# Clears in pieces, earlier index spreads and weights, a fill of zeros and a new order of the last steps in a recommender tower

### What is the reference?

```python
# sizes of tables: 12500, 125000, 1000, 1250, 12500, 12500, 1000, ...
e = jnp.stack([tbl_0[ids[:, 0]], tbl_1[ids[:, 1]], ..., tbl_25[ids[:, 25]]], axis=1)   # (512, 26, 128)
all_emb = jnp.concatenate([r_bottom_output[:, None, :], e], axis=1)                    # (512, 27, 128)
gram = jnp.einsum('bfd,bgd->bfg', all_emb, all_emb)
z = gram[:, _TRIU_I, _TRIU_J]                                                          # (512, 351)
h = jnp.concatenate([z, r_bottom_output], axis=1)                                      # (512, 479)
h = jnp.maximum(h @ W_top1 + b_top1, 0.0)                                              # 512 wide
h = jnp.maximum(h @ W_top2 + b_top2, 0.0)                                              # 256 wide
y = h @ W_top3
```

### What was edited?

The clears become four pieces each, put between the one-hots of tables 3 to 8. The 13 warming matmuls are split, 4 before the first two index spreads and 9 behind. The weights no longer wait for the last one-hot. 20 matmuls of zeros (f0) stand before the second gram. q23, q32, c1, a20 and a21 come earlier in the order, and the last tile's first and second layers (z1, z2) come before layer 2 and layer 3 of the tile before it (b2, c2).

```diff
--- before.py
+++ after.py
@@ -39,7 +39,8 @@
 IDBS = 3
 SPLITS = 3
 AHEAD = 2
-WARM = 13
+WARM = (4, 9)
+FILL = 20
 ONEHOT_TABLES = [f for f in range(NTAB) if VOCAB[f] == TROWS][:ONEHOT]
 GATHER_TABLES = [f for f in range(NTAB) if f not in ONEHOT_TABLES]
 
@@ -109,19 +110,23 @@
 
 ORDER = """
     o0 o1 q00 o2 q01 o3 q02 o4 r0 q03 o5 q10 o6 q11 o7 q12 o8 q13 o9
-    q20 g0 q21 q22 g1 a00 a01 a02 a03 q23 g2 b0 a10 a11 a12 a13 c0 q30 q31 b1
-    q32 q33 g3 a20 a21 a22 a23 c1 b2 c2
+    q20 g0 q21 q22 f0 g1 q23 a00 a01 a02 a03 g2 b0 a10 a11 a12 a13 c0 q30 q31 q32 b1 c1
+    a20 q33 a21 g3 a22 a23 z1 b2 z2 c2
 """
 
 
 def plan():
 
     steps = []
-    names = {"o": "onehot", "r": "bottom", "q": "quad", "g": "gram", "a": "layer1", "b": "layer2", "c": "layer3"}
+    names = {"o": "onehot", "r": "bottom", "q": "quad", "g": "gram", "a": "layer1", "b": "layer2", "c": "layer3", "f": "fill"}
+    ends = {"z1": "last_layer1", "z2": "last_layer2"}
     for word in ORDER.split():
+        if word in ends:
+            steps.append((ends[word], LAST, 0))
+            continue
         step = names[word[0]]
         steps.append((step, 0, int(word[1:])) if step == "onehot" else (step, int(word[1]), int(word[2:] or 0)))
-    return steps + [("last_layer1", LAST, 0), ("last_layer2", LAST, 0), ("last_layer3", LAST, 0)]
+    return steps + [("last_layer3", LAST, 0)]
 
 
 STEPS = plan()
@@ -285,7 +290,6 @@
                 load_table(sp, k)
                 if k == RAWS - 1:
                     sp.dma_start(bot[:], bottom.rearrange("(p t) d -> p t d", t=TILES)).then_inc(s_bottom, 16)
-            sp.wait_ge(s_turn, turn("onehot", 0, ONEHOT - 1))
             sp.dma_start(w1p[:], w1_pairs).then_inc(s_w1, 16)
             sp.dma_start(w1b[:], w1_bottom).then_inc(s_w1, 16)
             sp.dma_start(b1s[:], b1).then_inc(s_w1, 16)
@@ -367,7 +371,7 @@
             def gram(t):
                 wait_turns(pe, max(last_turn(t), FIRST_FILL - 1))
                 if t == 0:
-                    pe.wait_ge(s_pad, 1)
+                    pe.wait_ge(s_pad, TILES)
                 else:
                     pe.wait_ge(s_pairD, moved(DVE_SAMPLES, t))
                     pe.wait_ge(s_pairA, moved(ACT_SAMPLES, t))
@@ -425,9 +429,12 @@
                 last.then_inc(s_ymm, 1)
 
 
+            def fill(bank, times):
+                for _ in range(times):
+                    nc.tensor.matmul(bank.rearrange("p n b -> p (n b)"), zeros[:, 0:P], zeros[:], start=True, stop=True)
+
             pe.wait_ge(s_zeros, 1)
-            for _ in range(WARM):
-                nc.tensor.matmul(h1_ps[:, :, :].rearrange("p n b -> p (n b)"), zeros[:, 0:P], zeros[:], start=True, stop=True)
+            fill(work_ps[:, 0], WARM[0])
 
             def spread_ids(k):
                 if k >= 2:
@@ -438,6 +445,7 @@
             pe.wait_ge(s_idval, 1)
             for k in range(AHEAD):
                 spread_ids(k)
+            fill(work_ps[:, 0], WARM[1])
             pe.wait_ge(s_ident, 1)
             for step, t, i in STEPS:
                 if step == "bottom":
@@ -450,6 +458,8 @@
                     turn_quad(turn(step, t, i), t, i)
                 if step == "gram":
                     gram(t)
+                if step == "fill":
+                    fill(h2_ps[:, :, :], FILL)
                 if step == "layer1":
                     layer1(t, i)
                 if step == "layer2":
@@ -542,13 +552,15 @@
             low_parts(0)
             low_parts(0, 1)
             one_hot(0, 2, CHUNKS // 2)
-            nc.vector.memset(embT[:, :, NF:SLOT], 0.0).then_inc(s_pad, 1)
-            nc.vector.memset(pairs[:], 0.0).then_inc(s_clear, 1)
             for step, t, i in STEPS:
                 if step == "onehot" and i + 1 < ONEHOT:
                     one_hot(i + 1, 0, 1)
                     low_parts(i + 1)
                     one_hot(i + 1, 1, CHUNKS // 2)
+                    if 2 <= i < 2 + TILES:
+                        nc.vector.memset(embT[:, (i - 2) * P:(i - 1) * P, NF:SLOT], 0.0).then_inc(s_pad, 1)
+                    if 4 <= i < 4 + PAIR_CHUNKS:
+                        nc.vector.memset(pairs[:, i - 4, :], 0.0).then_inc(s_clear, 1)
                 if step in ("bottom", "onehot", "quad"):
                     n = turn(step, t, i)
                     if BY_DVE[n]:
@@ -556,7 +568,7 @@
                         move_turned(nc.vector.tensor_copy, n, step, t, i, s_turnD)
                 if step == "gram":
                     if t == 0:
-                        dve.wait_ge(s_clear, 1)
+                        dve.wait_ge(s_clear, PAIR_CHUNKS)
                     dve.wait_ge(s_gram, t + 1)
                     move_pairs(dve, nc.vector.tensor_copy, t, DVE_SAMPLES, s_pairD)
                 if step == "last_layer1":
@@ -615,7 +627,7 @@
                         move_turned(nc.scalar.copy, n, step, t, i, s_turnA)
                 if step == "gram":
                     if t == 0:
-                        act.wait_ge(s_clear, 1)
+                        act.wait_ge(s_clear, PAIR_CHUNKS)
                     act.wait_ge(s_gram, t + 1)
                     move_pairs(act, nc.scalar.copy, t, ACT_SAMPLES, s_pairA)
                 if step == "layer1" and i == N1 - 1:
```

### What did one profiled run look like?

How to read it: one execution, slowest core, us unless ns; L and a number is a source line. 1 busy time by engine, 2 the same in 40 slices (tenths; PEclk the granted TensorE clock), 3 DMA queues, 4 the chain that set the end, 5 groups by cost and what they waited for, 6 DMA issues and landing times.

```text
span 124.1 us, 2519 instructions
## 1 busy us (share of the span) xinstructions
PE 101.9 (82%) x1003; PEld 84.2 (68%) x1003; DVE 72.7 (59%) x144; ACT 71.8 (58%) x161; POOL 69.0 (56%) x71
## 2 busy tenths in 40 slices
PE   6919429999999999999792299957999969937992
PEld 2308127777787787888691199947998878926990
DVE  4068899777975977995008831892583423850112
ACT  4096920479788997756508911990599513982111
POOL 3887897788887788888787878787810000000000
PEclk9999985999999999999999657999999999999999
DMA  2699977627357111114992212121200000000000
GB/s 60 174 259 239 246 168 207 194 73 209 103 155 207 45 59 40 33 42 119 349 284 62 63 42 67 44 63 48 62 22 0 0 5 5 0 0 0 5 0 1
DMA packets 5561, 11.65 MB, mean 94 GB/s; under 512 B 1994, under 2 KB 3006, under 8 KB 5422
## 3 DMA queue, kind: packets, MB, share of 16 engines
q1 hardware_dynamic: 3482, 7.28, 20.8%
q0 software_dynamic: 2048, 4.20, 12.3%
q10 hardware_dynamic: 20, 0.02, 0.1%
HBM read 11.49 MB, written 0.00 MB: 93 GB/s over the span
## 4 chain that ended last, share of the span: by engine, by line
PE 70%; DVE 18%; ACT 8%; issue 3%; DVEq 0%
PE work_ps L359 16%; PE work_ps L361 15%; PE work_ps L379 14%; DVE pairs L510 9%; PE h_ps L416 5%; PE work_ps L347 4%; ACT pairs L510 4%; PE h_ps L430 4%; PE work_ps L390 3%; PE h_ps L390 3%; PE h_ps L435 2%; DVE embT L545 2%; DVE embT L497 2%; DVE pick L527 2%; DVE pairs L546 1%
## 5 line engine op out<-in xcount | busy, mean ns | idle before, releaser
L314 POOL DMA_INDIRECT emb<-in_tbl,idx x64 | 68.1, 1065 | 20.8 <-issue 18.9
L359 PE MATMUL work_ps<-pick,hi 125*128 125x512 f32 x80 | 33.3, 417 | 5.7 <-DVE lo L532 5.7
L510 DVE COPY pairs<-work_ps 27x128 f32<-27x128 f32 (+7 forms) x80 | 22.3, 279 | 22.7 <-PE work_ps L379 20.4
L527 DVE TENSOR_SCALAR pick<-idb,rowid 125x1024 fp32r<-125x1024 f32 x40 | 28.8, 759 | 10.5 <-PE work_ps L361 6.0
L497 ACT COPY embT<-work_ps 128x512 f32<-128x512 f32 x23 | 23.7, 1114 | 15.2 <-PE work_ps L361 15.2
L361 PE MATMUL work_ps<-pick,lo 125*128 125x512 f32 x80 | 32.1, 402 | 0.0
L510 ACT COPY pairs<-work_ps 27x128 f32<-27x128 f32 (+7 forms) x80 | 20.5, 256 | 19.0 <-PE work_ps L379 17.1
L359 PEld LDWEIGHTS work_ps<-pick,hi 125*128 125x128 f32 x80 | 15.7, 196 | 10.9 <-DVE lo L532 6.3
L379 PE MATMUL work_ps<-embT 128*59 128x54 f32 x512 | 16.9, 233 | 6.8 <-DVE embT L497 3.4
L379 PEld LDWEIGHTS work_ps<-embT 128*59 128x59 f32 x512 | 16.3, 149 | 7.8 <-DVE embT L497 3.8
L361 PEld LDWEIGHTS work_ps<-pick,lo 125*128 125x128 f32 x80 | 15.6, 195 | 3.0
(11 more groups left out here) (41 smaller groups left out, 56.1 us busy)
## 6 DMA issues: line engine op xcount, KB each, us to landing
raw<-in_tbl SPq DMA_DIRECT2D x9, 448.0 KB
emb<-in_tbl,idx POOLq DMA_INDIRECT x64, 2.9
w1p<-in_w_pairs SPq DMA_DIRECT2D x1, 1024.0 KB
w2s<-in_w SPq DMA_DIRECT2D x1, 512.0 KB
raw<-in_tbl SPq DMA_DIRECT2D x9, 52.0 KB
raw<-in_tbl SPq DMA_DIRECT2D x2, 224.0 KB
bot<-in_bottom SPq DMA_DIRECT2D x1, 256.0 KB, 9.3
w1b<-in_w_bottom SPq DMA_DIRECT2D x1, 256.0 KB
```

Source lines behind the costliest of these rows:

```text
L314: pool.indirect_dma_start(emb[:, t % 2, slot - FIRST_GATHERED, :], None, tables[f], bass.IndirectOffsetOnAxis(ap=idx[:, t, f:f + 1], axis= ...
L359: nc.tensor.matmul(acc, hi[:, k % SPLITS, chunk, :], pick[:, c, half, :], start=(c + half == 0), stop=False)
L510: copy(dst.rearrange("p g (k m) -> p g k m", k=BANKS), src.rearrange("p k m g -> p g k m")).then_inc(done, 1)
L527: nc.vector.tensor_scalar(pick[:, c], idb[:, k % IDBS], rowid[:, c:c + 1], None, ALU.is_equal).then_inc(s_pick, 1)
```

### How long did it take before?

| | before |
|---|---|
| median of 3 runs | 125.65 us (125.22 to 126.19) |
| the profiled execution | 125.89 us, span 124.1 us |
| TensorE busy | 101.9 us (82%) |
| VectorE busy | 72.7 us (59%) |
| ScalarE busy | 71.8 us (58%) |
| GpSimd busy | 69.0 us (56%) |
| DMA | 11.65 MB, mean 94 GB/s |

### What happened to the run time?

The kernel now needs 2.4% more time.

The changed kernel took 129.12 us (median of 4 runs, 127.79 to 130.19), the kernel before 125.49 us beside it: a ratio of 1.0245, 95% interval 1.015 to 1.034. Measured once more on another chip it took 129.80 us against 127.17 us: 1.017, interval 1.003 to 1.031. It is slower. The profiled execution took 127.79 us, its span is 126.0 us. One plain caution for all that follows: single runs of one kernel differ by 1.0 to 4.2 us, and in one kernel by 6.6 us, so stages are compared in the profiles, and kernels by the medians of all their runs; with the slow runs left out the medians would be 124.4 us for the last steps in the old order, 119.7 us for neither fill nor new last steps, and 120.1 us (one run) for the fill one step earlier, which would make those gains larger.

The account below looks back on a forecast made before the run. Three bounds in turn were announced, the one-hot tables up to 60 us, then gathers and TensorE's order and clock; terms summed to 0.4 to 2.1 us less, somewhat more from early weights: 124.0 us, range 121.0 to 126.6.

Parts of the forecast that it names:

- the front and what the fill does: Last one-hot table ends near 53 instead of 60.2 us; 20 fill matmuls behind q22 cost about 6 us.
- the gathers held still: Gathers of table rows don't move: last begins at 89.3 us, q20's land near 57 us, q22's near 67 us.
- the third gram's clock: Third gram, between the second and fourth: the prediction gave no term for its clock or time.
- The sum: Whole kernel: between 0.4 and 2.1 us less, somewhat more where early weights no longer delay q21 and q22.
- the stretch to the fourth gram: Third gram to fourth: c1, a20, a21, a 0.7 us wait added, 1.15 us copy wait removed; 12.0 become 14.4 us.
- half clock at the end: Last first layer, after 3.4 us of idle TensorE, at half clock for 1.8 us more; a way to slower, 127 us.
- the stretch from the fourth gram to the end: Fourth gram to kernel end: waits of 1.96 and 0.72 us go, so 23.9 become about 21.2 us.

### Why was the prediction wrong?

**The main cause.** The changed kernel is slower by 1.7 to 2.5% because two of its parts cost more than the rest brings. The clears in pieces, the early spreads and the early weights bring the first gram's end from 65.1 to 59.0 us; what each of these three brings was not measured apart. The fill, standing behind q22, takes 5.6 us away: with it alone taken out the kernel took 123.6 us instead of 129.1 to 129.8. The steps moved ahead of the fourth gram take 3.4 us away and give back 1.0: with q32, c1, a20 and a21 alone put back the kernel took 123.6 us. With neither the fill nor the new last steps it took 120.7 us where the kernel before took 127.5.

**Right: the front and what the fill does.** The forecast was a last one-hot table ending near 53 us; it ended at 54.2. The second table started at 12.75 us where 12.5 was forecast. The forecast also was that the fill would cost about 6 us behind the wait for q22 and take back what the front had won; the fill took 6.3 us, and the second gram started at 71.45 us, no sooner than before. The waits of the changed kernel say why: time in all, number of waits, the longest.

```profile
DVE pairs L520 <- PE work_ps L383: 25.1, 4, 8.8
ACT pairs L520 <- PE work_ps L383: 24.1, 4, 9.1
...
PE work_ps L351 <- DMA emb<-in_tbl,idx: 4.7, 2, 4.3
```

VectorE stood 8.8 and ScalarE 9.1 us before the pairs of the second gram, the longest waits in the kernel, and for 5.1 us of VectorE's TensorE was multiplying zeros. Behind 4.28 us of idle TensorE the fills' weight loads are 0.43 us apart up to 69.1 us, at the 1.2 GHz level (granted clock 0.50), and the last eight matmuls take about half of that each, so a fill behind an idle stretch pays the slow start itself. The Trainium skill ("TensorE: Matmul & The Clock Gate", Part 1: The HAM clock gate) says that the default state is the throttled one and that activity releases it; the trace agrees. The same 20 matmuls took 4.48 us when they were put ahead of q22, before the idle stretch.

**Failed: the gathers held still.** The forecast kept the gathers of the table rows at their old times, so that q22's would land near 67 us. They moved, to the good. The gathers' tile of the changed kernel, 40 to 94 us (duration ns min/median/max, first and last start):

```profile
L318 POOL DMA_INDIRECT emb<-in_tbl,idx x38: 941/945/1445, 39.1 to 86.2; - x38
```

The last one starts at 86.2 instead of 89.3 us, and those for q22 landed at 63.8 us, 2.6 us after the start of the last of them. GpSimd issues them one after the other, 0.94 us each with 0.3 between, once VectorE is out of the one-hot tables, and up to 1.53 us while it is in them; that stage is now over 6 us sooner at its end. In the two kernels those of 1.53 us, three of them now and four before, all begin inside VectorE's subtraction of the low parts, as in the timeline of the changed kernel:

```profile
24.16 1.22 DVE L542 TENSOR_TENSOR lo<-raw,hi 125x1024 fp32r<-125x1024 f32 x1
24.66 1.53 POOL L318 DMA_INDIRECT emb<-in_tbl,idx  x1 [0.30 <-issue]
...
28.88 1.22 DVE L542 TENSOR_TENSOR lo<-raw,hi 125x1024 fp32r<-125x1024 f32 x1
29.38 1.53 POOL L318 DMA_INDIRECT emb<-in_tbl,idx  x1 [0.30 <-issue]
```

The Trainium skill ("SBUF — State Buffer", Who interferes with whom) says that a VectorE instruction with two inputs in SBUF contends with a GpSimd instruction that reads SBUF. The subtraction has two, and the overlap fits; whether the gather reads SBUF at that time is not shown, and no run here isolated it. Nor can it be all: these gathers run on into the one-hot step behind the subtraction, and in the repeat of the changed kernel one of 1.61 us, from 14.01 us on, overlaps one-hot steps alone. The longest gather before, 2.56 us from 14.90 us on, spans the second clear and such a subtraction; two gathers that began inside the first clear took 0.95 and 0.94 us, so the first clear by itself did not lengthen them.

So the first gram, which the forecast let wait for gathers until 57.4 us, began at 55.35 us, held by the last table and the copy behind q20 alone, and the second ended at 75.1, 2.0 us better than before, where the forecast left 0.1 to 1.7 us. This error went the other way than the outcome. The early weights no longer delayed q21 and q22, as foreseen; what they may cost shows further ahead, where TensorE waited 0.44 us for gathers at 41 us in the changed kernel and 2.77 us at 38.5 us in one run of the kernel with the fill one step earlier.

**Failed: the third gram's clock was left out.** The sum had no term between the second gram and the third gram's end, so the third gram was taken as 3.7 us, as before. In the changed kernel it ran 5.24 us, partly at the 1.2 GHz level (granted clock 0.67 from 82.5 to 87.7 us), behind the same 2.3 us wait that had let it run at full clock before. Before (timeline of TensorE):

```profile
84.49 3.68 PE L379 MATMUL work_ps<-embT 128*59 128x54 f32 x128 [2.23 <-DVE embT L497]
```

Cost: 1.6 us. All five profiles with the fill show 5.24 us, the three without it 3.68 us. The clock that a fill buys in one step has to be followed through the next ones.

**Failed: the stretch to the fourth gram was 1.1 us too short.** From the end of the third gram to the start of the fourth the forecast was 14.4 us for 12.0, made of c1, a20, a21 and a 0.7 us wait, less a 1.15 us wait; it took 15.5. The 0.72 us wait ahead of c1 came as foreseen. The rest is mostly a wait that was not in the sum: q32, moved up right behind q31, stood 0.80 us for ScalarE's copy of q30 out of the same PSUM bank. With the four steps put back the stretch took 12.0 us.

**Failed: half clock at the end taken for the exception.** The forecast for the stretch from the fourth gram to the end was 21.2 us, with the half-clock case named as the way to slower, at 1.8 us. It came in all four profiles with that order: moving a20 and a21 ahead of the gram left TensorE idle for 3.86 us behind it, and the last tile's first layer took 6.2 us instead of 4.6. Windows of TensorE in the changed kernel (busy us of each engine with its instructions, then the granted clock, the DMA share and GB/s):

```profile
109.00:113.10 4.10, 0.25 (x3) 0.06 (x1) 3.64 (x13) 3.79 (x16) 0.00 (x0) 1.00 0.00 0
113.10:116.50 3.40, 3.39 (x18) 3.40 (x19) 0.10 (x1) 0.51 (x2) 0.00 (x0) 0.59 0.02 5
116.50:119.30 2.80, 2.80 (x24) 2.80 (x23) 0.60 (x2) 0.37 (x1) 0.00 (x0) 0.89 0.00 0
```

TensorE is busy for 0.25 of 4.1 us, and the clock is 0.59 right behind. The stretch took 22.9 us. With all four quarters of the first layer left behind the fourth gram the idle time was 1.09 us, the clock stayed up, and the same stretch took 21.2 us: the price forecast was that of a kernel with another order.

**The sum.** The forecast was 1.6 us less than before. The terms behind the second gram missed 1.6 us (third gram), 1.1 us (to the fourth) and 1.7 us (to the end), 4.4 in all, and the gathers gave back somewhat under 1 us; 1.9 us more was the outcome in the profile. The medians lie further apart, 2.6 and 3.6 us. The front's end varies by 2.4 us between two executions of the changed kernel, and 2 us of that is its first one-hot table, whose matmuls started 0.43 us apart in one and 0.23 us in the other; why the warming matmuls serve the one and not the other is not shown.

### What carries over to other kernels?

Matmuls of zeros that are to hold the clock up belong ahead of the wait that they bridge, not behind it: in program order behind a late DMA they start when the useful work could, and at half clock. Even in the right place they have to be measured: here the median was no better than without them. Work that fills a hole in a later stage may do best there even if it could run sooner: here about 3 us of work and two waits, pulled ahead of the fourth gram, delayed it by 3.4 us, and the hole that they left cost the clock of what followed. And when a front stage gets faster, work out again whether the next bound (here the gathers) moves with it: held still in the forecast, it moved by 3 us, and with neither the fill nor the new last steps all of the front's gain reached the end.

### What was not expected of the hardware?

- The fill moved the half clock instead of removing it: with it the second gram took 3.68 instead of 5.61 us and the third 5.24 instead of 3.68, in five profiles of four kernels and in both places of the fill, behind an idle stretch of 2.3 us that was the same without it. What makes the clock fall there was not isolated, and the fastest run with the fill one step earlier (120.13 us, mean granted clock 0.986, not profiled) had room for only one stretch at half clock, so it may have escaped this one.
- Thirteen warming matmuls, nine of them right before the first table, did not settle its pace: in two of the seven profiles that have them so its matmuls started 0.43 us apart up to about 13 us, in the five others 0.23 us.
- An indirect DMA held GpSimd for 0.94 us when VectorE was out of the tables, for 1.53 us where it began inside VectorE's subtraction of two SBUF operands (and for 1.61 us once without one), and once for 2.56 us. With VectorE's stage over sooner the 64th gather began 3.2 us earlier.
